# Retention in 64-token chunks, with fp32 scores on eight tiles of the array

## The chip, the cores and the metric

One Trainium2 chip, 8 cores, one program on all of them, each with 2 of the 16 batch items (512 tokens of width 128). The metric is the device time of the slowest core in microseconds. The cores exchange nothing.

## What is computed

```python
xn = _layernorm(x)                                   # x: (16, 256, 128)
# retention, 16 heads of 8
q, k, v = ((xn @ W.T).reshape(b, t, h, dh) for W in (W_q, W_k, W_v))
decay = jnp.where(diff >= 0, gammas[:, None, None] ** pow_, 0.0)   # gamma_h ** (i - j)
attn = jnp.einsum('bihd,bjhd->bhij', q, k) * decay[None] / scale
y = jnp.einsum('bhij,bjhd->bihd', attn, v)
yn = (y - mean) / jnp.sqrt(var + EPS)                # mean, var over the tokens of a head
retention = (yn.reshape(b, t, dm) * gn_weight + gn_bias) @ W_o.T
# experts: twice, 8 experts of 256 hidden
zn = _rmsnorm(z, norm_w); combine = _combine_weights(zn, w_macro, w_micro)
h = silu(einsum('td,efd->tef', zn, w1)); y = einsum('tef,edf->ted', h, w2)
z = z + einsum('ted,te->td', y, combine)             # z starts as xn
out = x + retention + z
```

Everything is fp32.

## The kernel before

**Tiling and stages.** A core holds its 512 tokens as four tiles of 128 (TI = 4, TB = 2 for an item). The expert network runs in two rounds of K = 16 steps. Step s of a round first issues the up product of hidden chunk s (`expert_up`, L434 to L445: three matmuls over 512 columns, high and low parts of weights and activations; for chunks 0 and 1 by halves in `half_up`, L447 to L467). ScalarE takes each chunk through Silu (L666). The down products of an expert (`expert_down`, L476, by `down_tile`, L471 and L473) are eight fp32 matmuls of 128 columns, and VectorE adds each of the four result tiles with its router weight (`weigh`, L798). The last two experts come in `ending` (L488) in halves, so that the next round's RMS norm can begin. Between the rounds stand, on TensorE, the value products of item 0, the transposes (L411) of the normed activations and the up products by halves, which wait for `zhi` (ScalarE, L644) and `zlo` (VectorE, L767).

**Order.** It is written out by hand. `PE_AT`, `ACT_AT`, `DVE_AT` and `POOL_AT` (L64 to L99) name for each extra piece of work the (round, step) at which each engine issues it, and `others` on each engine (L580, L698, L936, L1041) issues what is due. Each engine works its queue in order; semaphores alone tie them. The router's chain of 24 small VectorE operations (`router`, L816) is cut into 15 parts that are due in steps 0, 2 and 3. The low parts of the up weights come from `weights_low` (L759, L762) in steps 1, 3 and 5 of round one.

**Retention.** `x_transpose` (L414) and `ret_x` (L671) make xT. `ret_proj` (L510, L515) makes all queries and keys, feature by token, in the two score banks. ScalarE rounds them to high parts (L676), VectorE subtracts to low parts (`ret_parts_low`, L896) and scales the queries of the second half of the tokens with the decay (q1, L901). SP stores three copies of both in DRAM (L354 to L366) and loads them again as `kstack` (96 rows: four heads by three copies by eight features) and `qblk` (the same rows, zero outside of a head's own block, L368 to L378). GpSimd, VectorE and ScalarE zero qblk at the start (L1049, L1050, L963, L716). `ret_score` (L533, L545) then makes scores of four heads by 128 queries against 128 keys in one matmul over 96 rows with 512 columns; there are 16, eight for each item, and each waits for the mask product two before it. `ret_mask` (L913, L920) multiplies a whole bank by the decay into A. `ret_av` (L552 to L563) makes the values: 16 fp32 products a call (32 instructions), weights of 128 rows by 32 columns (one head's eight columns, the rest zeros), each on one of four column tiles. The part of earlier tokens comes through a state: keys and values per token (`ret_kv`, L517 to L525), decayed keys k0 (`ret_k0`, L904), their product (`ret_state`, L530), masked by head (L910), then times q1 (`ret_earlier`, L550). The statistics of a head's outputs: `ret_stats` (L926), GpSimd's `group_moments` and `group_affine`, a head mean on TensorE (L571), the norm on ScalarE (L695), the output product (L576) and its addition (`ret_add`, L933). Item 0's scores stand in steps 12 to 15 of round one, item 1's at the passage and in steps 4, 7 and 8 of round two, its values in step 10.

**Banks.** Eight PSUM banks: two up, two down, two score, mix and yy. mix and yy also serve as banks of transposes, keys and values, logits and outputs.

## Time and profile before

| | us |
|---|---|
| median of 3 runs | 86.1 (86.08 to 87.23) |
| the profiled execution's own time | 86.33 |
| its span, first to last instruction, slowest core | 84.7 |
| spans of the eight cores | 84.0 to 84.7 |
| granted TensorE clock, all cores | 0.998 to 1.000 |

The rows further down are of core 5, whose span is the longest. Times in them are microseconds from the span's start; means marked ns are of one instruction. PE is TensorE's matmuls, PEld its weight loads, DVE VectorE, ACT ScalarE, POOL GpSimd. An fp32 product shows as two LDWEIGHTS and two MATMUL instructions. A row of the timeline begins with the start, then comes how long the merged instructions took together. An instruction's own duration holds some time that overlaps with the next, so the pace of a series is read from start to start.

### The profile page before, as it was taken

How to read it: one execution, taken by the hardware profiler on the slowest of the kernel's cores; microseconds unless marked ns; L12 is line 12 of the kernel's file. 1: busy time of each engine (PE TensorE's matmuls, PEld its weight loads, DVE VectorE, ACT ScalarE, POOL GpSimd, SP SyncE). 2: the span in 40 equal slices, each digit the busy share in tenths (PEclk: the TensorE clock that was granted, in tenths of full speed). 3: DMA queues.
4: the chain of work that ended last, by engine and by line, in shares of the span. 5: the costliest groups of instructions: out<-in, count | busy, mean ns of one | idle time of the engine just before them, and what ended most of it. 6: DMA issues, size and time to landing. Idle time of an engine off the chain costs nothing.

```text
span 84.7 us, 2055 instructions; the slowest of 8 cores (84.0 to 84.7 us)
## 1 busy us (share of the span) xinstructions
PE 77.7 (92%) x602; PEld 67.3 (79%) x602; DVE 52.8 (62%) x184; ACT 31.9 (38%) x67; POOL 15.4 (18%) x38
## 2 busy tenths in 40 slices
PE   2999998999999979994999999999999999999970
PEld 2999875589989948892797859769899789989960
DVE  2998866988660456479887448775859521450890
ACT  3924379895223253022011225865205002525000
POOL 5988000000000000000014104265000013340000
PEclk9999999999999999999999999999999999999999
DMA  0978999632567881750000000000000000000011
GB/s 0 185 177 311 298 365 325 240 117 80 187 199 93 197 251 57 155 162 12 0 0 0 8 0 0 0 0 0 0 12 0 0 0 0 8 4 0 0 58 66
DMA packets 4538, 7.55 MB, mean 89 GB/s; under 512 B 560, under 2 KB 2736, under 8 KB 4400
## 3 DMA queue, kind: packets, MB, share of 16 engines
q1 hardware_dynamic: 4384, 7.34, 30.7%
q8 instruction: 5, 0.08, 0.5%
q10 hardware_dynamic: 144, 0.09, 0.4%
q14 instruction: 5, 0.04, 0.2%
HBM read 5.59 MB, written 1.84 MB: 88 GB/s over the span
## 4 chain that ended last, share of the span: by engine, by line
PE 66%; SPq 10%; DVE 7%; DMA 6%; issue 6%; ACT 1%; DVEq 0%; ACTq 0%
PE down L471 10%; PE down L473 10%; PE up L604 7%; DMA kstack<-query_key_parts 6%; PE up L443 5%; PE score L545 5%; PE yy L559 5%; PE up L444 4%; PE up L445 4%; SPq L358 4%; SPq L365 4%; DVE total L798 2%; SPq L373 2%; PE up L459 2%; PE up L465 2%
## 5 line engine op out<-in xcount | busy, mean ns | idle before, releaser
L666 ACT ACTIVATE hf<-up 128x512 f32<-128x512 f32 x32 | 19.0, 600 | 32.3 <-PE up L445 29.3
L471 PE MATMUL down<-w2nat,hf 128*128 128x128 f32 x112 | 21.7, 275 | 0.0
L473 PE MATMUL down<-w2nat,hf 128*128 128x128 f32 x112 | 21.7, 275 | 0.0
L471 PEld LDWEIGHTS down<-w2nat,hf 128*128 128x128 f32 x112 | 17.9, 191 | 1.2 <-issue 0.2
L473 PEld LDWEIGHTS down<-w2nat,hf 128*128 128x128 f32 x112 | 17.0, 192 | 0.0
L798 DVE SCALAR_TENSOR_TENSOR total<-down,combine_tok,total 128x128 f32<-128x128 f32 x28 | 8.1, 344 | 9.9 <-PE down L473 9.8
L443 PE MATMUL up<-zhi,w1hi 128*128 128x512 f32 x28 | 12.8, 457 | 0.3
L798 DVE SCALAR_TENSOR_TENSOR z_more<-down,combine_tok,z_more 128x128 f32<-128x128 f32 x28 | 8.1, 344 | 7.8 <-PE down L473 7.6
L920 DVE TENSOR_TENSOR A<-score,decay_sb 128x512 f32<-128x512 f32 x16 | 10.2, 681 | 1.5 <-PE score L545 1.4
L445 PE MATMUL up<-zlo,w1hi 128*128 128x512 f32 x28 | 11.0, 394 | 0.0
L444 PE MATMUL up<-zhi,w1lo 128*128 128x512 f32 x28 | 11.0, 394 | 0.0
L1000 POOL TENSOR_TENSOR rstd<-ms,hd 128x2 f32<-128x2 f32 x2 | 1.5, 750 | 37.0 <-DVE squares_dve L775 37.0
L545 PE MATMUL score<-qblk,kstack 96*128 96x512 f32 x16 | 5.8, 435 | 1.9 <-DVE A L920 1.2
L604 PE MATMUL up<-zeros 128*128 128x256 f32 x30 | 6.0, 387 | 1.6 <-DVE zeros L960 1.6
L443 PEld LDWEIGHTS up<-zhi,w1hi 128*128 128x128 f32 x28 | 5.3, 190 | 2.5 <-issue 1.9
L604 PEld LDWEIGHTS up<-zeros 128*128 128x128 f32 x30 | 5.9, 299 | 1.6 <-issue 1.6
L445 PEld LDWEIGHTS up<-zlo,w1hi 128*128 128x128 f32 x28 | 5.3, 188 | 1.2
L444 PEld LDWEIGHTS up<-zhi,w1lo 128*128 128x128 f32 x28 | 5.3, 190 | 0.7 <-issue 0.2
L545 PEld LDWEIGHTS score<-qblk,kstack 96*128 96x128 f32 x16 | 2.6, 189 | 3.3 <-issue 3.2
L559 PE MATMUL yy<-A,vpad 128*32 128x128 f32 x128 | 4.3, 276 | 0.0
L559 PEld LDWEIGHTS yy<-A,vpad 128*32 128x32 f32 x128 | 3.2, 109 | 0.5
L1049 POOL MEMSET qblk<- 96x4096 f32 x1 | 3.5, 3508 | 0.4 <-POOLq L1066 0.4
(141 smaller groups left out, 104.7 us busy)
## 6 DMA issues: line engine op xcount, KB each, us to landing
query_key_parts<-parts SPq DMA_DIRECT2D x12, 128.0 KB, 3.0
w1nat<-w SPq DMA_DIRECT2D x4, 256.0 KB, 6.4
w2nat<-w SPq DMA_DIRECT2D x4, 256.0 KB, 7.8
decay_sb<-decay SPq DMA_DIRECT2D x1, 1024.0 KB, 10.0
qblk<-query_key_parts SPq DMA_DIRECT2D x8, 96.0 KB
kstack<-query_key_parts SPq DMA_DIRECT2D x2, 384.0 KB
xin<-x SPq DMA_DIRECT2D x1, 256.0 KB, 2.9
wproj<-w_proj SPq DMA_DIRECT2D x1, 256.0 KB, 6.0
```

Of the source, the lines that this page charges most:

```text
L443: pe.matmul(o, w1hi[:, k, :], zhi[:], start=True, stop=False)
L444: pe.matmul(o, w1lo[:, k, :], zhi[:], start=False, stop=False)
L445: pe.matmul(o, w1hi[:, k, :], zlo[:], start=False, stop=True).then_inc(s_up, 1)
L471: pe.matmul(o[:, toks], hf[:, FC * e, toks], w2nat[:, FC * e, :], start=True, stop=False, skip_group_check=True)
L473: return pe.matmul(o[:, toks], hf[:, FC * e + 1, toks], w2nat[:, FC * e + 1, :], start=False, stop=True, skip_group_check=True)
L545: pe.matmul(score[n % 2][:, :], kstack[:, b, g, toks], qblk[:, :, b, g, toks], start=True, stop=True)\
L559: mm = pe.matmul(yy[32 * g:32 * g + 32, t * P:(t + 1) * P], vpad[:, b, t, g, h, :, :].rearrange("p a d -> p (a d)"), A[:, t, g, h, :], sta ...
L604: pe.matmul(up[0][:, 0:T], zeros[:, 0:P], zeros[:], start=True, stop=True)
L666: act.activation(hf[:, k, :], up[n % 2][:, :], ACT.Silu).then_inc(s_h, 1)
L798: dve.scalar_tensor_tensor(out=dst, in0=src, scalar=combine[:, e // PG, e % PG, t:t + 1], in1=dst, op0=ALU.mult, op1=ALU.add).then_inc(s_a ...
L920: dve.tensor_tensor(A[:, t, g].rearrange("p h q -> p (h q)"), score[n % 2][:, :], decay_sb[:, g, :], ALU.mult).then_inc(s_A, 1)
L1049: pool.memset(qblk[:, 0:2].rearrange("p h b g n -> p (h b g n)").bitcast(F32), 0.0)
```

## The change

- Chunks of 64 tokens (C = 4 an item) instead of 128. Heads are paired; a pair's two sides take 64 partitions each, so a score tile is 64 keys by 64 queries for each of two sides.
- Scores are fp32 from kT and a masked copy of the queries (`qmask`, four copies, each with the rows of one head of a group of 32 kept), on tiles of 32 rows by 64 columns: eight of them, four banks. A burst is two chunks: 16 products. Four bursts, in steps 8, 10, 12 and 14 of round one, hold both items' scores.
- The stores and loads through DRAM, qblk, kstack and their zeroing are gone; the decay table is 128 by 512 instead of 128 by 2048.
- The values take two heads a product (128 rows: two sides of 64 keys), 64 columns; both items' values stand after round one's ending, around the transposes.
- Three states an item instead of one, summed by VectorE; keys and values come on column tiles of 64.
- Extra work is issued in another order on each engine, and the head mean, moments, affine part and addition are done once for both items.

The core of the diff; functions whose change follows from these are left out:

```diff
-GH = 4
-G = H // GH
-COPIES = 3
+C = T // 64
+Q = T // C
+PAIRS = H // 2
+QUARTERS = 4
+QP = PAIRS // QUARTERS
+QROWS = P // QUARTERS
+STATES = C - 1
+BURST = 2
...
-    "down": ((0, 6), (0, 7), (0, 9), (0, 10), (0, 13), (0, 14),
-             (1, 7), (1, 8), (1, 10), (1, 11), (1, 13), (1, 15)),
-    "score": ((0, 12), (0, 12), (0, 13), (0, 13), (0, 14), (0, 14), (0, 15), (0, 15),
-              (0, K + 1), (0, K + 1), (1, 4), (1, 4), (1, 7), (1, 7), (1, 8), (1, 8)),
-    "values": ((0, K), (0, K), (1, 10), (1, 10)),
-    "head_mean": ((1, 3), (1, 12)),
-    "output": ((1, 8), (1, 15)),
+    "down": ((0, 6), (0, 7), (0, 9), (0, 11), (0, 13), (0, 14),
+             (1, 6), (1, 7), (1, 9), (1, 11), (1, 13), (1, 14)),
+    "score": ((0, 8), (0, 10), (0, 12), (0, 14)),
+    "head_mean": (1, 3),
+    "output": (1, 8),
...
+    "masked": (0, 3),
     "keys": ((0, 4), (0, 5)),
     "state": ((0, 6), (0, 7)),
...
+        qT = sb("qT", [P, ITEM])
+        kT = sb("kT", [P, ITEM])
+        qmask = sb("qmask", [P, 2 * QP, ITEM])
+        q1 = sb("q1", [P, BC, STATES * Q])
+        vpad = sb("vpad", [P, BC, C, QUARTERS, QP, QP, 2, DH])
+        k0 = sb("k0", [P, BC, STATES, Q, 2])
+        A = sb("A", [P, BC, C, QUARTERS, QP * Q])
+        score_bank = (score[0], score[1], mix, yy)
...
             def norm_transpose(r, n):
+                if r > 0 and n == 0:
+                    pe.wait_ge(s_A, QUARTERS * BC * C // BURST)
...
             def ret_kv(b):
+                o = kv_bank[b][:, :].rearrange("p (a c n) -> p a c n", a=2, c=C)
+                for c in range(C):
+                    toks = slice(b * T + c * Q, b * T + (c + 1) * Q)
+                    for side in range(2):
+                        rows = slice(Q * side, Q * (side + 1))
+                        if c < STATES:
+                            mm = pe.matmul(o[rows, :, c, :], xT[:, toks], wproj[:, 1:3, side::2], start=True,
+                                           stop=True, tile_position=(0, Q * side), skip_group_check=True)
...
             def ret_state(b):
-                pe.wait_ge(s_k0, b + 1)
+                pe.wait_ge(s_k0, 2 * (b + 1))
                 pe.wait_ge(s_v, V_COPIES * (b + 1))
+                for c in range(STATES):
+                    mm = pe.matmul(kv_bank[b][:, c * Q:(c + 1) * Q], k0[:, b, c].rearrange("p n s -> p (n s)"),
+                                   v0[:, b, c * Q:(c + 1) * Q], start=True, stop=True, skip_group_check=True)
+                mm.then_inc(s_state, 1)
+
+            def ret_score(n):
                 if n == 0:
+                    pe.wait_ge(s_keys, 1)
+                    pe.wait_ge(s_qmask, 2 * QP)
+                    pe.wait_ge(s_state_sb, STATES * BC)
+                wait(pe, s_A, QUARTERS * n)
+                for place in range(BURST):
+                    toks = slice((BURST * n + place) * Q, (BURST * n + place + 1) * Q)
+                    for side in range(2):
+                        for quarter in range(QUARTERS):
+                            rows = slice(QROWS * quarter, QROWS * (quarter + 1))
+                            o = score_bank[quarter][Q * side:Q * (side + 1), place * P:(place + 1) * P]
+                            mm = pe.matmul(o, kT[rows, toks], qmask[rows, side::2, toks], start=True, stop=True,
+                                           tile_position=(QROWS * quarter, Q * side), skip_group_check=True)
+                mm.then_inc(s_score, 1)
+
+            def ret_av(b):
+                if b == 0:
+                    pe.wait_ge(s_q1, BC)
+                    pe.wait_ge(s_A, QUARTERS * BC * C // BURST)
+                for c in range(C):
+                    o = yy[:, b * T + c * Q:b * T + (c + 1) * Q]
+                    if c > 0:
+                        pe.matmul(o, state[:, b, c - 1, :], q1[:, b, (c - 1) * Q:c * Q], start=True, stop=False,
+                                  skip_group_check=True)
+                    for pair in range(QP):
+                        for quarter in range(QUARTERS):
+                            mm = pe.matmul(o[QROWS * quarter:QROWS * (quarter + 1)],
+                                           vpad[:, b, c, quarter, pair].rearrange("p t s d -> p (t s d)"),
+                                           A[:, b, c, quarter, pair * Q:(pair + 1) * Q], start=(c == 0 and pair == 0),
+                                           stop=(pair == QP - 1), tile_position=(0, QROWS * quarter),
+                                           skip_group_check=True)
                 mm.then_inc(s_av, 1)
...
             def others(r, s):   # TensorE
                 for n in due(PE_AT["logits"], (r, s)):
                     logits(*divmod(n, BC))
+                for m in due(PE_AT["project"], (r, s)):
+                    ret_proj(m)
+                for b in due(PE_AT["state"], (r, s)):
+                    ret_state(b)
+                for b in due(PE_AT["keys_values"], (r, s)):
+                    ret_kv(b)
+                for n in due(PE_AT["score"], (r, s)):
+                    ret_score(n)
                 for n in due(PE_AT["down"], (r, s)):
                     expert_down(*divmod(n, WHOLE))
...
-                others(r, 0)
                 if r == 0:
                     x_transpose()
+                others(r, 0)
...
                 if r == 0:
-                    ret_av(0, 0)
-                    ret_earlier(0)
+                    ret_av(0)
                     norm_transpose(1, 0)
-                    ret_av(0, 1)
+                    ret_av(1)
...
+            def ret_masked():
+                dve.wait_ge(s_queries, 1)
+                dve.wait_ge(s_tail, 16)
+                for n in range(2 * QP):
+                    dve.tensor_scalar(qmask[:, n, :], qT[:], tail_of("own")[:, n:n + 1], None, ALU.mult)\
+                        .then_inc(s_qmask, 1)
+                for b in range(BC):
+                    dve.tensor_tensor(q1[:, b, :], qT[:, b * T + Q:(b + 1) * T], tail_of("qdecay"), ALU.mult)\
+                        .then_inc(s_q1, 1)
...
             def ret_k0(b):
                 dve.wait_ge(s_v, V_COPIES * (b + 1))
+                for side in range(2):
+                    rows = slice(Q * side, Q * (side + 1))
+                    dve.tensor_tensor(k0[rows, b, :, :, side], kv_bank[b][rows, 0:STATES * Q]
+                                      .rearrange("p (c n) -> p c n", c=STATES),
+                                      tail_of("kdecay_tok")[rows].rearrange("p (c n) -> p c n", c=STATES),
+                                      ALU.mult).then_inc(s_k0, 1)
...
+            def ret_mask(n):
+                item, first = divmod(BURST * n, C)
+                dve.wait_ge(s_score, n + 1)
+                for quarter in range(QUARTERS):
+                    dve.tensor_tensor(A[:, item, first:first + BURST, quarter, :],
+                                      score_bank[quarter][:, 0:BURST * P].rearrange("p (c n) -> p c n", c=BURST),
+                                      decay_sb[:, quarter, :].unsqueeze(1).broadcast_to([P, BURST, QP * Q]),
+                                      ALU.mult).then_inc(s_A, 1)
```

VectorE's `ret_state` now makes, for an item, one copy of 64 elements, two additions of 64 and three products of 128 with the head mask. On VectorE `others` issues, in this order: router, w1_low, state, keys, mask products, weighings, and `ret_masked` last. On ScalarE queries and keys are each one copy of 512 (as the high parts were), and the values of an item take two copies of 256 elements on 64 partitions and one of 192. VectorE zeroes k0 (768 elements) instead of its part of qblk.

## Rows read from the trace of the kernel before

**Rows 1.** The page, busy time by engine: us, share of the span, instructions.

```profile
PE 77.7 (92%) x602; PEld 67.3 (79%) x602; DVE 52.8 (62%) x184; ACT 31.9 (38%) x67; POOL 15.4 (18%) x38
```

**Rows 2.** Busy time by stage: stretch, its length, then busy us of each engine.

```profile
19.19:41.16 21.97, 20.07 (x137) 17.51 (x135) 13.05 (x38) 6.41 (x14) 0.00 (x0) 1.00 0.52 133
...
51.03:84.70 33.67, 30.93 (x264) 27.38 (x262) 18.69 (x68) 11.04 (x23) 6.88 (x27) 1.00 0.03 9
```

**Rows 3.** The score matmuls that waited (timeline), and the stretches around them.

```profile
31.75 0.70 PE L545 MATMUL score<-qblk,kstack 96*128 96x512 f32 x2 [0.62 <-DMA kstack<-query_key_parts]
...
40.22 1.06 PE L545 MATMUL score<-qblk,kstack 96*128 96x512 f32 x2 [1.16 <-DVE A L920]
...
31.00:31.75 0.75, 0.13 (x2) 0.03 (x1) 0.03 (x1) 0.65 (x2) 0.00 (x0) 1.00 0.62 216
...
38.90:40.22 1.32, 0.16 (x2) 0.03 (x1) 1.32 (x5) 0.60 (x1) 0.00 (x0) 1.00 0.02 6
40.22:41.16 0.94, 0.81 (x3) 0.37 (x3) 0.81 (x2) 0.00 (x0) 0.00 (x0) 1.00 0.00 0
```

**Rows 4.** The chain that ended last: start, us, what. One score pair of it.

```profile
34.94 0.47 PE score L545 x2
```

**Rows 5.** Timeline of TensorE in round one.

```profile
10.76 0.25 PE L430 MATMUL mix<-router_w,zlo 128*128 128x12 f32 x1
10.87 0.26 PE L428 MATMUL mix<-router_w,zhi 128*128 128x24 f32 x1
...
19.19 0.38 PE L471 MATMUL down<-w2nat,hf 128*128 128x128 f32 x2
...
20.98 0.39 PE L530 MATMUL yy<-v,k 128*128 128x128 f32 x2
21.12 0.48 PE L443 MATMUL up<-zhi,w1hi 128*128 128x512 f32 x1
```

**Rows 6.** Timeline of TensorE around the values of item 1, round two.

```profile
66.32 1.08 PE L559 MATMUL yy<-A,vpad 128*32 128x128 f32 x32
67.33 0.49 PE L550 MATMUL yy<-q,state 128*128 128x128 f32 x2
67.75 1.08 PE L559 MATMUL yy<-A,vpad 128*32 128x128 f32 x32
68.76 0.50 PE L443 MATMUL up<-zhi,w1hi 128*128 128x512 f32 x1
```

**Rows 7.** Timeline of TensorE between 44.88 and 44.93 us alone.

```profile
44.90 0.32 PE L559 MATMUL yy<-A,vpad 128*32 128x128 f32 x4
```

**Rows 8.** Timeline of VectorE in round one.

```profile
16.11 1.28 DVE L896 TENSOR_TENSOR parts<-score,parts 128x512 fp32r<-128x512 f32 x2
...
17.71 0.15 DVE L876 SCALAR_TENSOR_TENSOR rt<-rt 128x4 f32<-128x4 f32 x1
...
19.27 0.69 DVE L762 TENSOR_TENSOR w1lo<-w1nat,w1hi 128x512 fp32r<-128x512 f32 x1
19.88 0.28 DVE L906 TENSOR_TENSOR k<-yy,tl 128x128 f32<-128x128 f32 x1
20.08 0.68 DVE L762 TENSOR_TENSOR w1lo<-w1nat,w1hi 128x512 fp32r<-128x512 f32 x1
20.68 0.28 DVE L906 TENSOR_TENSOR k<-mix,tl 128x128 f32<-128x128 f32 x1
```

**Rows 9.** Groups of VectorE by line and shape: busy us, mean ns of one.

```profile
L781 DVE TENSOR_SCALAR zn<-z_more,rstd 128x128 f32<-128x128 f32 x4 | 1.0, 282 | 0.7 <-POOL rstd L1000 0.7
...
L906 DVE TENSOR_TENSOR k<-mix,tl 128x128 f32<-128x128 f32 x1 | 0.3, 281 | 0.0
```

**Rows 10.** Timeline of TensorE at the start of round two.

```profile
48.79 0.38 PE L411 MATMUL down<-hd,zn 128*128 128x128 f32 x2
49.12 0.71 PE L545 MATMUL score<-qblk,kstack 96*128 96x512 f32 x2
...
50.48 0.36 PE L465 MATMUL up<-zlo,w1hi 128*128 128x256 f32 x1
```

More of the change, by code:

```diff
@@ L79 @@
     "tanh": ((0, 2), (1, 2)),
-    "parts": ((0, 2), (0, 3)),
+    "queries": (0, 2),
+    "keys": (0, 3),
     "values": ((0, 4), (0, 5)),
-    "mean": ((1, 3), (1, 12)),
-    "norm": ((1, 6), (1, 14)),
+    "mean": (1, 3),
+    "norm": ((1, 6), (1, 7)),
 }
@@ new lines, in ret_kv @@
+                for c in range(C):
[5 more added lines that the diff above has]
+                                           stop=True, tile_position=(0, Q * side), skip_group_check=True)
+                        else:
+                            mm = pe.matmul(o[rows, 1, c, :], xT[:, toks], wproj[:, 2, side::2], start=True,
+                                           stop=True, tile_position=(0, Q * side), skip_group_check=True)
@@ new lines, in ret_head_mean, with ret_out @@
+            def ret_head_mean():
+                pe.wait_ge(s_logit_sb, 2)
+                pe.wait_ge(s_gn, 7)
+                pe.matmul(mix[:, T:T + 2 * BC], tail_of("headmean"), ghm[:].rearrange("p a b -> p (a b)"), start=True,
+                          stop=True).then_inc(s_gn_ps, 1)
+            def ret_out():
+                pe.wait_ge(s_yn, BC)
+                for t in range(TI):
+                    mm = pe.matmul(mix[:, t * P:(t + 1) * P], ynT[:, t // TB, t % TB, :], wproj[:, 3, :], start=True,
+                                   stop=True, skip_group_check=True)
@@ L702, in others @@
                     weights_high(g)
-                for m in due(ACT_AT["parts"], (r, s)):
-                    ret_parts_high(m)
+                if (r, s) == ACT_AT["queries"]:
+                    ret_queries()
+                if (r, s) == ACT_AT["keys"]:
+                    ret_keys()
                 for b in due(ACT_AT["values"], (r, s)):
                     ret_v(b)
-                for b in due(ACT_AT["mean"], (r, s)):
-                    ret_mean(b)
+                if (r, s) == ACT_AT["mean"]:
+                    ret_mean()
                 for b in due(ACT_AT["norm"], (r, s)):
@@ L792, in weigh @@
                     dve.wait_ge(s_acc, acc_of(r, e - 1, t))
-                if r > 0 and t == 0:
-                    wait(dve, s_attn, sum(last_before(at) < e for at in DVE_AT["attention"]))
+                if r > 0 and t == 0 and last_before(DVE_AT["attention"]) < e:
+                    dve.wait_ge(s_attn, 1)
                 bank_of = {LAST: ending_bank.get((e, t)), LAST - 1: ending_bank.get((e, t // TB))}
@@ L923, in ret_stats @@
-            def ret_stats(b):
-                dve.wait_ge(s_av, TB * (b + 1))
-                wait(dve, s_gn, GN_OPS * b)
-                dve.bn_stats(gst[:], yy[:, 0:T]).then_inc(s_gn_stats, 1)
-            def ret_add(b, e):
-                tiles = slice(b * TB, (b + 1) * TB)
-                dve.wait_ge(s_wo, b + 1)
+                if b == 0:
+                    dve.wait_ge(s_zero_v, 2)
+                for side in range(2):
+                    rows = slice(Q * side, Q * (side + 1))
+                    dve.tensor_tensor(k0[rows, b, :, :, side], kv_bank[b][rows, 0:STATES * Q]
+                                      .rearrange("p (c n) -> p c n", c=STATES),
+                                      tail_of("kdecay_tok")[rows].rearrange("p (c n) -> p c n", c=STATES),
+                                      ALU.mult).then_inc(s_k0, 1)
@@ L931, in ret_add, with ret_stats @@
+            def ret_stats():
+                dve.wait_ge(s_av, BC)
+                for b in range(BC):
+                    dve.bn_stats(gst[:, b, :], yy[:, b * T:(b + 1) * T]).then_inc(s_gn_stats, 1)
+            def ret_add(e):
+                dve.wait_ge(s_wo, 1)
                 dve.wait_ge(s_acc, acc_of(1, e, TI - 1))
-                wait(dve, s_attn, b)
-                dve.tensor_tensor(total[:, tiles, :], mix[:, 0:T].rearrange("p (t d) -> p t d", t=TB),
-                                  total[:, tiles, :], ALU.add).then_inc(s_attn, 1)
+                dve.tensor_tensor(total[:], mix[:, :].rearrange("p (t d) -> p t d", t=TI), total[:], ALU.add)\
+                    .then_inc(s_attn, 1)
@@ L942, in others @@
                     weights_low(g)
+                for b in due(DVE_AT["state"], (r, s)):
+                    ret_state(b)
+                for b in due(DVE_AT["keys"], (r, s)):
+                    ret_k0(b)
+                for n in due(PE_AT["score"], (r, s)):
+                    ret_mask(n)
                 for n in due(PE_AT["down"], (r, s)):
@@ L945, in others @@
                         weigh(*divmod(n, WHOLE), t)
[L946 to L957 removed]
+                if (r, s) == DVE_AT["masked"]:
+                    ret_masked()
+                if (r, s) == DVE_AT["attention"]:
+                    ret_add(last_before((r, s)))
             dve.memset(spare[:], 0.0).then_inc(s_spare, 1)
@@ new lines, in group_moments @@
+                me, ve, mo, vo = (gst[:, :, n] for n in (1, 2, 4, 5))
+                pool.wait_ge(s_gn_stats, BC)
+                pool.tensor_tensor(gsq[:, 0], me, me, ALU.mult).then_inc(s_gn, 1)
+                pool.tensor_tensor(gsq[:, 1], mo, mo, ALU.mult).then_inc(s_gn, 1)
+                pool.tensor_tensor(gsq[:, 2], ve, vo, ALU.add).then_inc(s_gn, 1)
+                pool.tensor_tensor(ghm[:, 0], me, mo, ALU.add).then_inc(s_gn, 1)
+                need(3)
+                pool.tensor_scalar(gsq[:, 2], gsq[:, 2], 2.0 / T, None, ALU.mult).then_inc(s_gn, 1)
```

317 lines of the change are left out of this document (99 added, 218 removed).

## The prediction

> **What bounds the kernel now.** I read the page's busy line first [rows 1]: TensorE is busy in 92% of the span, the next engine in 62%. Then the table by stage [rows 2]: from 19.19 to 41.16 us TensorE is busy for 20.07 of 21.97 us, and of the last 33.67 for 30.93, the rest being almost all tail after the last matmul. So the time is TensorE's work in program order plus few waits, and the change is a trade of TensorE time in three stages: first round (19.19 to 41.16), the passage between the rounds (44.90 to 51.03), second round. The removed DRAM trip is on the path only where the score matmuls wait: [rows 3] show 0.75 us from 31.00 (released by the kstack transfer), 1.32 us from 38.90 (by the mask product before), and 0.94 us for the next pair, which costs 0.47 elsewhere [rows 4]. That is 0.75 + 1.32 + 0.47 = 2.5 us, the whole price of the old waits.
>
> **TensorE prices.** In [rows 5] an instruction with only 12 or 24 columns starts 0.11 us after the one before, as do those of the down products with 128 columns (eight products, 16 instructions, fill 19.19 to 20.98). So with 128x128 weights an fp32 product (two instructions) costs 0.22 us from 128 columns down: 64 columns save nothing. Column tiles differ [rows 6]: 32 instructions on four tiles take 1.01 us. Eight rounds of four at 0.11, that is 0.88, and 0.13 for entry and exit. Four starts lie within 0.03 us [rows 7], so the tiles stream together. I take half a round's time, 0.055, for 64 columns, since only the streaming is left to bound it: the bounds are 0.027 (from 32 columns of weights by the same 0.11 per 128) and 0.11.
>
> **Start.** The zeroing of qblk on three engines goes, and VectorE zeroes the smaller k0 instead; the transposes of x now stand ahead of the router's products, which moves work and adds none. The first can only begin things earlier, the second can delay the router's chain on VectorE by the four transposes. Both end before the wait that comes next, which swallows what TensorE gains. I count nothing; the bounds are a few tenths either way.
>
> **The wait before the state products.** In the new order step (0, 6) issues state(0) ahead of down(0), and it waits for both halves of k0, at the end of a longer VectorE queue. By [rows 8]: removed are the low parts and q1, 16.11 to 17.71, 1.60 us. The router's remaining chain (17.71 to 19.27, 1.56) starts at 16.11 and ends at 17.67; w1_low(2) takes 0.61 (19.27 to 19.88), to 18.28. Then four qmask products of 512 elements at 0.60 each (the pace of w1_low, 20.08 to 20.68), to 20.68; two q1 of 192 columns, between 0.20 (128) and 0.60 (512), at 0.27, to 21.22; two k0 halves of 192, 0.54 more, to 21.76. With 0.1 for the signal, state(0) starts at 21.86. TensorE is there at about 20.0: 19.19 plus an estimate of 0.4 for each keys-and-values step, now eight products of 128 or 64 columns on two column tiles, each over four streams' time of 0.11 side by side with another. So it idles some 1.9 us, and whatever those steps cost, up to 1.3 us each, is swallowed by it. Behind it in its queue stand down(0) and all up products. Three state products at 0.22 end at 22.52, and down(0) starts at about 22.55 instead of 19.19: +3.36, less the old state product of 0.14: +3.22. state(1) costs 0.66 against 0.14: +0.52. No wait follows: VectorE's seven small operations per item (an estimate of 1.3 us, at 0.2 for 128 elements) and four weighings fit below the next down and up products, and the first score step comes at 28.2, after state(1) is done (27.3).
>
> How fast the qmask products go matters. [Rows 9] show the one operation of this kind, a one-operation tensor_scalar with a pointer scalar: 282 ns for 128 elements from SBUF, as long as the tensor_tensor L906 (281). At its pace 512 elements cost 0.60 us. The Trainium skill (VectorE: DVE Perf Modes, Mode 2×_2P) says that fp32 tensor_scalar in SBUF delivers two elements a cycle where tensor_tensor delivers one. The row doesn't show the gap; were the rule to hold here, four products would take about 1.3 us together instead of 2.4, an estimate (rival a).
>
> **Scores.** Removed in round one: four pairs of 0.47 [rows 4], 1.88 us. Added: four bursts of 16 products, 32 instructions, on eight tiles (32 rows by 64 columns) with 128 streamed columns. No row shows row tiles. Bounds: all eight together, four rounds of 0.11 plus 0.18 for entry and exit = 0.62; only the two column tiles together, 16 rounds, 1.95. I take 0.62, since the nearest row [rows 6] has every tile of its mode together. 2.48 - 1.88 = +0.60. The masks become four of 256 elements a burst, 0.34 each, 1.36 us, while at least one up and one down product (2.5 us) lie before the next burst, so the 2.5 us of old waits go. If VectorE were late there, it would first cost the overlap with a down product, not TensorE. First round: 3.22 + 0.52 + 0.60 - 2.5 = **+1.84**.
>
> **Passage.** Removed: two value blocks of 1.01 and one wide state product of 0.42 (it has drains on both sides [rows 6]). Added, for both items: per item four value blocks of 16 instructions, 4 x 0.055 + 0.13 = 0.35, and three wide state products of 64 columns, 0.42 less half a stream of 0.05 = 0.37. 4 x 0.35 + 3 x 0.37 = 2.52, twice 5.04 against 2.44: +2.60. Nothing covers it: [rows 10] show transposes, a scores pair, then the up products by halves, the last of whose kind waits for zlo until 50.48. That wait starts when the transposes end, and these come after both value blocks. The score pair that filled 0.66 of it goes, its time stays as idleness: 0. The bank wait of norm_transpose for the last mask is long fulfilled. Passage: **+2.60**.
>
> **Second round.** Removed: three score pairs, 1.41; the second values, 66.32 to 68.76, 2.44 [rows 6]; one head mean, 0.15. Four output products stand together instead of two and two: 0. The down products move a step forward; the first weighing waits for total from GpSimd as before, and TensorE needs that weighing only at down(2), which now has down(1), three up products and the four output products (5 us) before it. SP's queue holds only the output then. Behind the last up product no down product stands now: the ending's second expert may wait 0.1. Second round: 1.41 + 2.44 + 0.15 = 4.00, **-4.0**; the 0.1 I leave to the rounding.
>
> **Sum.** +1.84 + 2.60 - 4.0 = +0.4. The profiled execution took 86.33 us (span 84.7, and 1.6 around it); it lies 0.2 over the median of 86.1. 86.33 + 0.44 = 86.8, and on the median's scale 86.6.
>
> **Rivals.**
> (a) Qmask streams at double pace. Between 128 and 512 elements the pace grows from 0.20 to 0.60 us [rows 8], so 512 elements stream for 0.53 of their 0.60; half of that, four times, is 1.1 us off the wait: 85.5. Against it stands L781's row. 0.10. The rule above would make it so.
> (b) Faster: the passage and the wait both shrink. If switches between tile modes cost nothing beyond streaming, 14 drains of about 0.1 in the two value steps go, -1.4; with 0.8 off the wait (three of four masks at double pace) -2.2: 84.4. For it: the 0.13 at a block's ends is my division of 1.01. Against: the wide product with two instructions takes 0.42 where its like takes 0.22. 0.18.
> (c) Slower: the tiles of a burst are served four at a time. Place: the four score bursts; price: eight rounds of 0.11 and 0.15 = 1.03 each, +1.6: 88.2. It decides from a burst of about 0.95 us on (+1.3 over my sum passes 2%). For it: starts come in fours in [rows 7]; against: there are only four tiles in that mode. 0.15. Only two at a time: 1.95 each, +5.3: 91.9. 0.07.
> (d) Slower by a floor per instruction. Were the average of 31.6 ns in [rows 6] (1.01 us / 32) such a floor and not streaming, a burst would take 1.01 + 0.16 = 1.17 (+2.2 for four) and 16 instructions of a value block 0.51 instead of 0.22 (+2.3 for eight blocks): 91.1. It decides from some 20 ns on. The starts in [rows 7] speak against it. 0.08. The Trainium skill (TensorE: Matmul & The Clock Gate, "Wait — 56ns, not 53.3ns?") states a floor of about 25 ns from start to start, however few columns; by it the sum would be 89.4, an estimate, and the four starts within 0.03 us don't agree with it.
>
> **Numbers.** Forecast 86.6, chance 0.42. About 2% is what a measurement of this kernel can tell from no change, that is 84.4 and 87.8. Faster 0.18 (b); within 0.52 (the forecast and a); slower 0.30 (c and d). The range leaves out the pairwise case above and the best of (b) below: 84.3 to 90.0. The likeliest case alone: 85.6 to 87.6.
>
> **What would show it.** In the profile after: TensorE idle before state(0), about 1.9 us, released by k0; a qmask product of 0.6 us pace; score bursts of 0.62; value steps of 2.5 each; the second round's first router product 4.4 us later than 51.03 (+1.84 + 2.60) and the last matmul only 0.4 later. Wrong if the wait before state(0) is absent, if a burst takes over 0.95, or if a value block with 64 columns takes as long as before.

## The result, and the profile after

| | kernel before | changed kernel |
|---|---|---|
| median, us | 86.29 (86.08 to 87.23, 4 executions) | 88.94 (88.28 to 89.06, 4 executions) |
| profiled execution, us (span of its slowest core) | 86.33 (84.7) | 89.0 (87.4) |
| TensorE busy in the slowest core | 77.7 us | 79.9 us |
| bytes by DMA | 7.55 MB | 3.69 MB |

The ratio is 1.026, with an interval from 1.020 to 1.033: the changed kernel is slower. The time is 2.3 us over the forecast of 86.6, in the upper half of the stated range and outside that of the likeliest case.

The first view is the list of cores, because the page alone misleads here. Span and mean granted clock of three cores of the changed kernel:

```profile
core 0: 87.4 us, clock 0.980
...
core 3: 85.4 us, clock 1.000
...
core 5: 85.9 us, clock 1.000
```

Four of the eight cores have a mean clock of 0.98 and end at 86.7 to 87.4; the other four, at 0.996 or 1.0, end at 85.4 to 85.9. The page is of core 0, one of the four. Its rows for TensorE and its clock, in 40 slices of the span:

```profile
PE 79.9 (91%) x752; PEld 68.4 (78%) x752; DVE 52.2 (60%) x197; ACT 31.0 (35%) x65; POOL 8.4 (10%) x24
...
PEclk9999999999999999999999999965999999999999
```

The first of them answers [rows 1]: 2.2 us more TensorE time, and part of that is only a slower clock in two slices (the digits 6 and 5), two thirds of the way in. So the gap has two parts, what the work costs at the full clock, and what the clock costs. Core 5 has the full clock and was the slowest core before, so it serves for the first. By stage, as in [rows 2]:

```profile
21.15:22.33 1.18, 0.00 (x1) 0.03 (x1) 1.12 (x4) 1.06 (x3) 0.00 (x0) 1.00 0.02 7
22.33:44.04 21.71, 21.71 (x264) 18.70 (x265) 15.39 (x53) 4.78 (x8) 0.00 (x0) 1.00 0.01 2
44.04:56.39 12.35, 11.52 (x190) 9.61 (x188) 6.41 (x23) 2.39 (x8) 1.50 (x2) 1.00 0.00 1
56.39:85.90 29.51, 26.85 (x190) 24.16 (x188) 13.98 (x58) 11.29 (x22) 4.36 (x15) 1.00 0.03 10
```

Before, the three boundaries were 41.16, 51.03 and 84.70. So the first round ends 2.88 later (forecast 1.84), the passage takes 12.35 instead of 9.87, +2.48 (forecast +2.60), and the second round 29.51 instead of 33.67, -4.16 (forecast -4.0). The sum is +1.20; forecast was +0.44. The old waits inside the first round ([rows 3]) are gone: from 22.33 to 44.04 TensorE is busy all the time.

TensorE's timeline on core 5, round one:

```profile
10.85 0.78 PE L397 MATMUL yy<-hd,z_more 128*128 128x128 f32 x4
11.67 0.25 PE L408 MATMUL mix<-router_w,zhi 128*128 128x24 f32 x1
...
22.33 0.85 PE L520 MATMUL yy<-v,k 128*128 128x64 f32 x6 [1.18 <-DVE k L901]
23.02 0.44 PE L451 MATMUL down<-w2nat,hf 128*128 128x128 f32 x2
...
28.47 0.40 PE L425 MATMUL up<-zlo,w1hi 128*128 128x512 f32 x1
28.80 0.32 PE L537 MATMUL score<-qmask,kT 32*64 32x128 f32 x2
...
28.85 0.32 PE L537 MATMUL yy<-qmask,kT 32*64 32x128 f32 x1
28.96 0.27 PE L537 MATMUL score<-qmask,kT 32*64 32x128 f32 x2
...
29.18 0.28 PE L537 MATMUL score<-qmask,kT 32*64 32x128 f32 x2
...
29.42 0.50 PE L423 MATMUL up<-zhi,w1hi 128*128 128x512 f32 x1
```

The new wait is there: state(0) waits for k0 and down(0) starts at 23.02, not at 19.19 ([rows 5]). A burst is four rounds of eight tiles, 0.11 us apart after the first; eight products start within 0.05 us. It takes 0.62 from its first start to the next up product. But the up product ahead of the burst started at 28.47, and such a product normally hands over after 0.23, so the entry into the tile mode costs 0.10 more: 0.72 a burst.

The router's products begin at 11.67, behind the four transposes of x; in [rows 5] they were under way at 10.76. What this does to VectorE, on the same core:

```profile
12.80 0.26 DVE L795 TENSOR_REDUCE logit<-mix 128x48 f32<-128x96 f32 x1 [1.29 <-PE mix L410]
...
18.60 0.69 DVE L753 TENSOR_TENSOR w1lo<-w1nat,w1hi 128x512 fp32r<-128x512 f32 x1
19.21 1.67 DVE L889 TENSOR_SCALAR qmask<-qT,tl 128x512 f32<-128x512 f32 x4
20.80 0.62 DVE L892 TENSOR_TENSOR q<-qT,tl 128x192 f32<-128x192 f32 x2
21.34 0.73 DVE L901 TENSOR_TENSOR k<-yy,tl 64x192 f32<-64x192 f32 x2
```

The reduction of the logits, which started at 11.56 before the change, starts at 12.80, and the masks at 19.21 where the prediction had 18.28. The four masks then take 1.59 (19.21 to 20.80), 0.40 each, not 0.60.

Not all of these 1.24 us come from the new order. The four transposes take 0.82 (10.85 to 11.67), but this core also ends its half steps 0.34 later than before (10.85 against 10.51, where the router's products began). In the changed kernel the cores reach this place at different times: the first router product starts between 11.04 and 11.81 on the eight cores, before the change between 10.49 and 10.78. What precedes a row must therefore be looked at before rows of two kernels are compared.

The passage, TensorE of core 5:

```profile
47.88 0.43 PE L553 MATMUL yy<-A,vpad 128*32 128x64 f32 x16
48.24 0.43 PE L549 MATMUL yy<-q,state 128*128 128x64 f32 x2
48.61 0.43 PE L553 MATMUL yy<-A,vpad 128*32 128x64 f32 x16
...
54.15 0.38 PE L391 MATMUL down<-hd,zn 128*128 128x128 f32 x2
55.25 0.36 PE L439 MATMUL up<-zhi,w1hi 128*128 128x256 f32 x1 [0.71 <-ACT zhi L631]
55.44 0.27 PE L442 MATMUL up<-zhi,w1lo 128*128 128x256 f32 x1
55.84 0.36 PE L445 MATMUL up<-zlo,w1hi 128*128 128x256 f32 x1
...
56.39 0.18 PE L408 MATMUL mix<-router_w,zhi 128*128 128x24 f32 x1
```

A value block of 16 instructions and a wide product both take 0.36 to 0.37 (starts 47.88, 48.24, 48.61), against 1.01 and 0.42 in [rows 6]. Then TensorE idles for 0.71 us on zhi and some 0.28 more ahead of the last kind: 55.44 to 55.84 is 0.40 where a half step is 0.12 long.

And here the clock falls. Windows of two microseconds: length, busy time (PE first), then the clock (the first column after POOL's). First core 0, then core 1 of the same execution:

```profile
54.00:56.00 2.00, 1.17 (x9) 0.79 (x7) 0.69 (x2) 0.47 (x1) 0.00 (x0) 1.00 0.04 8
56.00:58.00 2.00, 2.00 (x14) 1.90 (x15) 0.81 (x5) 1.08 (x2) 1.23 (x7) 0.89 0.00 0
58.00:60.00 2.00, 2.00 (x7) 1.54 (x6) 1.27 (x9) 1.02 (x4) 0.00 (x0) 0.50 0.00 0
```

```profile
54.00:56.00 2.00, 1.17 (x9) 0.88 (x8) 1.15 (x3) 0.52 (x2) 0.00 (x0) 1.00 0.00 0
56.00:58.00 2.00, 2.00 (x15) 1.83 (x14) 0.84 (x7) 1.20 (x3) 1.24 (x7) 1.00 0.03 8
58.00:60.00 2.00, 1.90 (x9) 1.27 (x9) 1.47 (x10) 1.80 (x7) 0.35 (x2) 1.00 0.00 0
```

Both cores have the same 1.17 us of work in the two microseconds of the gap. Core 0 drops to half shortly after (0.50, which is 1.2 of its 2.4 GHz), and in 58 to 60 starts 7 products where core 1 starts 9. Core 1 never drops. In this execution the four slow cores all drop here, and nowhere else.

### The profile page after: what moved, and what is told of

Its sections match the earlier page's. It is cut to its first block, busy times and chain, and to the rows that moved or that the text cites. A ratio compares the mean times of both kernels' runs of the same rounds, so it can differ in the third digit from the quotient of the medians.

```text
span 87.4 us, 2274 instructions; the slowest of 8 cores (85.4 to 87.4 us)
## 1 busy us (share of the span) xinstructions
PE 79.9 (91%) x752; PEld 68.4 (78%) x752; DVE 52.2 (60%) x197; ACT 31.0 (35%) x65; POOL 8.4 (10%) x24
## 2 busy tenths in 40 slices
DMA packets 2298, 3.69 MB, mean 42 GB/s; under 512 B 240, under 2 KB 880, under 8 KB 2288
## 4 chain that ended last, share of the span: by engine, by line
PE 73%; DVE 9%; DMA 6%; issue 5%; ACT 2%; SPq 0%; DVEq 0%; ACTq 0%
PE down L451 14%; PE down L453 14%; PE up L423 8%; PE up L424 6%; PE up L425 6%; DMA w1nat<-w 6%; PE yy L553 3%; PE yy L549 3%; PE score L537 2%; PE up L439 2%; PE up L445 2%; DVE qmask L889 2%; PE up L451 1%; DVE total L789 1%; PE mix L408 1%
## 5 line engine op out<-in xcount | busy, mean ns | idle before, releaser
L423 PE MATMUL up<-zhi,w1hi 128*128 128x512 f32 x28 | 14.1, 502 | 0.8 <-DVE w1lo L753 0.6
L424 PE MATMUL up<-zhi,w1lo 128*128 128x512 f32 x28 | 11.6, 416 | 0.0
L425 PE MATMUL up<-zlo,w1hi 128*128 128x512 f32 x28 | 11.5, 412 | 0.0
L553 PE MATMUL yy<-A,vpad 128*32 128x64 f32 x128 | 3.4, 225 | 0.0
L624 ACT ACTIVATE w1hi<-w1nat 128x512 fp32r<-128x512 f32 x4 | 2.5, 629 | 2.6 <-DMA w1nat<-w 2.6
L753 DVE TENSOR_TENSOR w1lo<-w1nat,w1hi 128x512 fp32r<-128x512 f32 (+1 forms) x5 | 2.9, 584 | 0.9 <-ACT w1hi L624 0.8
L933 DVE TENSOR_TENSOR A<-score,decay_sb 128x256 f32<-128x256 f32 x8 | 3.0, 419 | 0.7 <-PE yy L537 0.7
L758 DVE SCALAR_TENSOR_TENSOR zlo<-down,hd,zhi 128x256 fp32r<-128x256 f32 x2 | 1.0, 483 | 3.8 <-ACT zhi L631 3.8
L439 PE MATMUL up<-zhi,w1hi 128*128 128x256 f32 x8 | 2.5, 318 | 0.7 <-ACT zhi L631 0.7
```

The costliest lines, as they stand in the source:

```text
L423: pe.matmul(o, w1hi[:, k, :], zhi[:], start=True, stop=False)
L424: pe.matmul(o, w1lo[:, k, :], zhi[:], start=False, stop=False)
L425: pe.matmul(o, w1hi[:, k, :], zlo[:], start=False, stop=True).then_inc(s_up, 1)
L439: pe.matmul(o, w1hi[:, k, :], zhi[:, cols], start=True, stop=False, skip_group_check=True)
L553: mm = pe.matmul(o[QROWS * quarter:QROWS * (quarter + 1)], vpad[:, b, c, quarter, pair].rearrange("p t s d -> p (t s d)"), A[:, b, c, quar ...
L753: dve.tensor_tensor(w1lo[:, cols, :], w1nat[:, cols, :], w1hi[:, cols, :].bitcast(F32), ALU.subtract)\
```

## The experiments

Nine runs, on three chips. On these chips the kernel before, too, often ran with some cores below the full clock, so its median there was 87.25, 87.91 and 89.25 us and a ratio against it says too little. The table therefore goes by core, over all executions of a kernel but one (of "values twice", said there): how many cores had a mean clock of 0.981 or less ("fallen"), and the median span of those at 0.995 or more ("full"). A core between the two counts as neither. Differences in the last column below some 0.5 us are not read: which cores are full differs from row to row.

| kernel | chip | median, us | fallen cores | full cores, us |
|---|---|---|---|---|
| before, profiled execution | first | 86.33 | 0 of 8 | 84.3 |
| changed | first | 88.94 | 11 of 32 | 85.8 |
| before | A | 87.25 | 75 of 184 | 84.3 |
| changed again | A | 88.89 | 9 of 48 | 85.9 |
| masks late | A | 89.13 | 10 of 48 | 85.4 |
| logits first | A | 88.39 | 21 of 96 | 85.2 |
| transposes early | A | 86.99 | 0 of 96 | 84.3 |
| before | B | 87.91 | 47 of 184 | 84.2 |
| gap filled | B | 87.70 | 0 of 96 | 85.7 |
| values twice | B | 89.0 | 0 of 40 | 86.8 |
| masks and scores late | B | 87.19 | 15 of 96 | 84.5 |
| all four moves | B | 84.79 | 0 of 48 | 82.9 |
| before | C | 89.25 | 52 of 88 | 84.2 |
| all four moves again | C | 86.24 | 45 of 88 | 82.7 |

The kept traces show two kinds of fall. One is that of the result: a single core goes down to 0.50 or little more between 56 and 62 us. The other takes all four cores of one die to 0.81 for some microseconds, between 68 and 76 us on chip A and between 62 and 74 on chip C, while TensorE is busy all the time, as here in core 0 of the transposes-early kernel:

```profile
70.00:72.00 2.00, 2.00 (x16) 1.96 (x15) 0.23 (x1) 0.87 (x2) 0.00 (x0) 0.81 0.00 0
```

On chip A the second kind appears in cores 0 to 3 of all four kernels with a kept trace; it alone gives mean clocks of 0.986 to 0.989 there and of 0.978 or 0.979 on chip C, so it counts as fallen in some rows of the table and not in others. Cores 4 to 7 of that chip are free of it in these traces, and there the first kind can be counted alone.

**The changed kernel again**, with no edit, beside the three that follow.

> The changed kernel once more, beside the kernel before, as the base of the next three. In its profile four cores of eight had a granted clock of 0.980 over the run, half clock for some 3.7 us from about 57.8 us on, and spans of 86.7 to 87.4; the others 0.996 to 1.000 and 85.4 to 85.9. Theory one (the clock fall belongs to the change): again two or more cores of nearly every execution show 0.98, and the kernel before shows none; ratio 1.02 to 1.035. Rival (chance of one call's chips): no core falls, and the ratio is 1.015 (85.7 against 84.4 us).

Measured: 88.89 us, ratio 1.016 (1.007 to 1.025); full cores 85.9 against 84.3. The work costs 1.6 us here, 1.5 in the first comparison (85.8 against 84.3), and the fallen cores are again later than the full ones. But the kernel before did not stay free of falls, as theory one had it: 75 of its 184 cores are fallen, and the ratio is that of the rival. That a slower clock adds to the cost of the change is so in the first comparison, and not shown on this chip.

**Masks late.** The masks and q1 go two steps back, so that state(0) no longer waits for them.

```diff
-    "masked": (0, 3),
+    "masked": (0, 5),
...
                 if b == 0:
                     dve.wait_ge(s_zero_v, 2)
+                    dve.wait_ge(s_tail, 16)
```

> The masked queries and q1 on VectorE are made at the end of step (0, 5) instead of (0, 3), behind the products of k0. Theory one (state(0) waits because k0 stands behind them): TensorE's wait of 1.2 us before L520 goes, time 1.0 to 1.3 us less than the changed kernel. Rival (VectorE only moves the wait: the states or the first score burst, which needs the masked queries, come late): the wait is found before the first score burst or at down(2), and less than 0.4 us is gained.

Measured: 89.13 us, ratio 1.017 (1.008 to 1.025). TensorE of core 4:

```profile
20.41 0.82 PE L520 MATMUL yy<-v,k 128*128 128x64 f32 x6
...
27.98 0.33 PE L537 MATMUL score<-qmask,kT 32*64 32x128 f32 x2 [1.05 <-DVE state L910]
```

state(0) starts 1.3 earlier than in the changed kernel on this chip (21.70) and without a wait, and the first score burst then waits 1.05 for VectorE; the up product behind it starts at 28.60 against 28.79. The wait was only moved. It is not the masks' place that costs, but that VectorE's whole queue of this stretch must end before the first burst.

**Logits first.** The router's products go ahead of the transposes of x again.

```diff
-                if r == 0:
-                    x_transpose()
                 others(r, 0)
+                if r == 0:
+                    x_transpose()
```

> The router's products stand ahead of the transposes of x again, as before the change. Theory one (the router chain on VectorE began 1.2 us later, 12.80 instead of 11.56 us, and its low weights and k0 with it): the first reduction is back at about 11.7, the wait before up product 4 (0.61) goes and k0 comes 0.8 to 1.0 earlier; 0.8 to 1.2 us less than the changed kernel. Rival (the chain is paced by ScalarE's tanh and the first loads, not by the logits): less than 0.3 us.

Measured: 88.39 us, ratio 1.009 (1.004 to 1.015). TensorE of core 4:

```profile
10.56 0.17 PE L408 MATMUL mix<-router_w,zhi 128*128 128x24 f32 x1
...
12.99 0.67 PE L495 MATMUL score<-xT,wproj 128*128 128x512 f32 x1 [0.28 <-ACT xT L658]
```

The logits start at 10.56 instead of 11.04 and state(0) at 21.58 instead of 21.70, which looks like 0.1 us. But here this core ended its half steps at 10.56, in the changed kernel at 10.23. Counted from there, state(0) comes after 11.02 us instead of 11.47: the order gives 0.45. It moves the logits by 0.81 (11.04 less 10.23); the rest is lost on the way, in VectorE's router chain:

```profile
11.62 0.26 DVE L795 TENSOR_REDUCE logit<-mix 128x48 f32<-128x96 f32 x1 [0.42 <-PE mix L410]
...
14.36 0.17 DVE L846 TENSOR_SCALAR rt<-rt 128x16 f32<-128x16 f32 x1 [0.37 <-ACT rt L646]
```

The chain now waits 0.37 for ScalarE, whose small operations stand in its queue behind xT, and xT is late because its transposes are. So the rival was right in kind, but the order still gives more than its 0.3. The full cores' median is 0.7 lower than the changed kernel's, and the intervals of the two ratios overlap.

**Transposes early.** The second transposes of the passage go ahead of item 1's values, so that zhi is made under them.

```diff
                 half_up(r, 1, 0)
-                if r > 0:
-                    norm_transpose(r, 1)
                 half_up(r, 0, 1)
...
                     norm_transpose(1, 0)
+                    norm_transpose(1, 1)
                     ret_av(1)
```

> The transposes of the second half of the tokens for round two are issued before the values of item 1 instead of after the first half's up products. Theory one (the half clock after the passage comes from the idle stretch in which the up products wait for zhi and zlo, 54.4 to 55.8): that idleness, 0.9 us, is gone and no core falls to 0.98; the slowest core gains 0.9 + 1.5 = 2.4 us. Rival (the sparse work of the values on narrow tiles, 48 to 53 us, makes it fall): the idleness goes, 0.9 us is gained, but some cores still show 0.98 and the slowest is 1.5 us over the others.

Measured: 86.99 us, ratio 0.996 (0.991 to 1.002), 1.9 under the changed kernel. Core 4, TensorE's timeline and a window of the passage:

```profile
50.30 0.44 PE L391 MATMUL mix<-hd,zn 128*128 128x128 f32 x2
50.58 0.38 PE L391 MATMUL down<-hd,zn 128*128 128x128 f32 x2
...
54.97 0.17 PE L408 MATMUL mix<-router_w,zhi 128*128 128x24 f32 x1
```

```profile
54.00:56.00 2.00, 2.00 (x19) 2.00 (x18) 0.40 (x2) 1.09 (x2) 1.24 (x7) 1.00 0.03 8
```

No idle time is left in the passage, and no core of 96 is fallen. From the first value block to the first router product it is 7.21 us (47.76 to 54.97) against 8.50 in the changed kernel on the same core (47.25 to 55.75): 1.3 us by the work alone. The full cores' median fell by 1.6. On cores 4 to 7 of this chip, where only the first kind of fall is seen, 5 of 24 are fallen in the changed kernel, 5 of 24 with the masks late, 12 of 48 with the logits first, and 0 of 48 here. On cores 0 to 3 the second kind goes on: 46 of the 96 cores have a mean clock between 0.984 and 0.990, so the time still isn't that of full cores.

**Gap filled.** Five idle products of 256 columns after the second transposes, into a bank that nobody reads then, tell whether the fall needs TensorE's idleness: they fill the gap without shortening the wait.

```diff
                 if r > 0:
                     norm_transpose(r, 1)
+                    for _ in range(5):
+                        pe.matmul(score[1][:, 0:T], zeros[:, 0:P], zeros[:], start=True, stop=True)
```

> The changed kernel with five matmuls of zeros (256 columns, into score bank 1, results unused) behind the transposes of the second half at the passage, where TensorE idles 0.7 to 0.8 us; nothing else moves. Theory one (that idleness lets single cores fall to half clock for up to 3.7 us afterwards): no core shows a stretch at half clock; undisturbed cores keep their time (85.3 to 86), the median falls by 1 to 1.5 us against the changed kernel. Rival one (the narrow-tile work of the values does it): single cores still fall, no gain. Rival two (turn_early gained only the idle time): no gain either.

Measured: 87.70 us, ratio 1.009 (1.004 to 1.014). Core 4:

```profile
53.62 0.83 PE L605 MATMUL score<-zeros 128*128 128x256 f32 x5
54.58 0.36 PE L439 MATMUL up<-zhi,w1hi 128*128 128x256 f32 x1
```

```profile
54.00:56.00 2.00, 1.76 (x14) 1.41 (x13) 1.15 (x3) 0.76 (x2) 0.17 (x2) 1.00 0.00 0
```

The half steps resume no earlier (54.58, against 54.61 in the changed kernel), the full cores stand at 85.7 as before, and no core of 96 is fallen or in between. The changed kernel itself didn't run on this chip; one that keeps the gap did ("masks and scores late"), and 15 of its 96 cores are fallen. That ties the fall to the gap. In its median the kernel is 1.2 us faster than the changed one (88.9 to 87.7), by work that computes nothing, but these are medians of two chips.

**Values twice.** With the transposes early, item 1's values are computed twice (the second result replaces an equal first one): 2.5 us more of narrow tiles with no idleness behind. If the fall came from long narrow-tile work and not from the gap, it should come back.

```diff
                     norm_transpose(1, 1)
+                    ret_av(1, done=False)
                     ret_av(1)
```

> turn_early with the values of item 1 computed twice in a row at the passage (same result): 2.5 us more of narrow-tile work with its mode switches, no new idleness. Theory one (idleness, not sparse work, makes the clock fall): no core at half clock, time 2.5 us over turn_early, which also prices a value step. Rival (sparse work does it): single cores at half clock again, up to 4 us over turn_early.

Measured: 89.0 us, ratio 1.022 (1.013 to 1.030). Its profiled execution was disturbed as a whole (261 us, with two cores at a mean clock of 0.58 and 0.55) and is left out, so no view of it is shown. In the five others all 40 cores were full, at 86.3 to 87.5, 2.5 above the transposes-early kernel (on the other chip): the price of one item's values, and no fall. So in these 40 cores narrow-tile work alone did not drop the clock. Whether the gap would, without narrow-tile work ahead of it, no run shows.

**Masks and scores late.** The masks as above, and each burst one step later, so that it asks for the masks when they exist.

```diff
-    "score": ((0, 8), (0, 10), (0, 12), (0, 14)),
+    "score": ((0, 9), (0, 11), (0, 13), (0, 15)),
...
-    "masked": (0, 3),
+    "masked": (0, 5),
```

> mask_late with the four score bursts one step later (9, 11, 13, 15). mask_late moved the wait: state(0) started at once, but the first burst then waited 1.05 us for VectorE's states. Theory one (the wait goes when both the masked queries and the burst stand later): no wait of TensorE over 0.3 us between 20 and 44 us, undisturbed cores 1.1 us faster than in the changed kernel. Rival (VectorE's queue is full through step 9 and the wait moves on, or the last burst in step 15 delays the ending, which needs its score bank): under 0.4 us.

Measured: 87.19 us, ratio 0.997 (0.991 to 1.004); full cores at 84.5, 1.4 under the changed kernel, with a wait of 0.35 left at the first burst, over the 0.3 that theory one allowed, and one of 0.6 for the low weights ahead of it, which the changed kernel has too. Both ends had to move together. Fifteen of 96 cores fell all the same, as the passage's gap is still there; core 2:

```profile
52.00:54.00 2.00, 1.34 (x24) 1.01 (x12) 0.00 (x0) 0.47 (x1) 0.00 (x0) 1.00 0.00 0
...
56.00:58.00 2.00, 2.00 (x7) 1.61 (x7) 1.43 (x9) 0.72 (x2) 0.57 (x3) 0.57 0.04 8
```

**All four moves** (masks late, scores late, logits first, transposes early), each edit as above.

> All four moves together: masked queries after k0, bursts one step later, logits ahead of the transposes of x, transposes of the second half ahead of the values of item 1. If they add up on an undisturbed core: 1.1 + 0.1 + 0.9 = 2.1 us under the changed kernel, and no half clock: 1.5 us under the changed kernel's median besides. That is 85.3 to 85.8 in a chip on which the kernel before takes 87.25, faster than both. Rival (the router chain, not k0, bounds the next steps): 0.5 to 1 us less of that gain.

Measured: 84.79 us, ratio 0.975 (0.967 to 0.982). Two lines of its page:

```profile
PE 78.0 (94%) x752; PEld 67.4 (81%) x752; DVE 52.1 (63%) x197; ACT 31.0 (37%) x65; POOL 8.5 (10%) x24
...
PEclk9999999999999999999999999999999999999998
```

The cores' spans are 82.4 to 83.8, none is fallen. The interval leaves open whether the gain passes 2%. The full cores gain 3.0 (85.9 to 82.9); the parts measured alone are 1.6 (transposes), 1.4 (masks and scores) and 0.45 (logits, on one core), so they nearly add up. TensorE's wait of 0.6 for the low weights is gone here, and one of 0.3 for xT has come. A second look at it on another chip:

> The same kernel as the one with all four moves, against the kernel before on whatever chip comes. If the time was the work's, no core is at a mean clock of 0.98, the cores' spans lie at 82.4 to 83.8 us and the ratio at 0.97 to 0.985. If it was one chip's bad runs of the kernel before (87.9 us in median there, against 86.3 beside the changed kernel), the time stays 84.8 and the ratio is 0.98 to 0.99; over 0.99 would mean that the gain was not real.

Measured: 86.24 us beside 89.25 for the kernel before, a ratio of medians of 0.966 without an interval, since all cores of one die were below the full clock with either kernel. With the four moves it is the second kind of fall: cores 0 to 3 at 0.81 between 62 and 74 us, TensorE busy 2.00 of every 2.00. The full cores stand at 82.7 against 84.2. The gain at the full clock, 1.3 to 1.5 us, came out on two chips; the expectation that no core would fall did not hold there.

## Why the prediction missed

The likeliest case was 85.6 to 87.6 and the result 88.94, so the forecast itself was off, though the range held the time. That is luck more than insight: its upper part was there for score tiles served four at a time and for a floor per instruction, and neither came true. None of the three signs that were named for being wrong appeared either. By the prediction's steps:

- **Start: "both end before the wait that comes next ... I count nothing."** This step failed. The transposes of x did not end in a wait of TensorE; they stand ahead of the router's products, and the router's chain is the head of the VectorE queue that the new wait ends. A step that is moved ahead of a chain's first link is paid where the chain ends. The chain began 1.24 us late and the masks 0.93 late. Undoing the order gave back 0.45 at state(0), because xT, and with it ScalarE's part of the chain, is then late. Another 0.34 is the later start of core 5, which the prediction did not have either.
- **The wait before state(0).** The mechanism was right, the size off by 0.47: 23.02 for down(0) against 22.55. TensorE's own idleness was 1.18 and not 1.9, since it came to this place at 21.15 and not at 20.0; as the prediction said, the wait swallows that. The terms are 0.93 later masks, 0.81 less for the masks, 0.22 more for the k0 halves (0.76 for two, sized 0.54) and 0.13 more for the signals.
- **The masks' pace.** It was read wrong, and rival (a) had the pace right: it took 0.81 us off the wait, where (a) had 1.1. The changed kernel's groups show why; VectorE by line and shape, core 0:

```profile
L889 DVE TENSOR_SCALAR qmask<-qT,tl 128x512 f32<-128x512 f32 x4 | 1.7, 481 | 0.0
...
L772 DVE TENSOR_SCALAR zn<-z_more,rstd 128x128 f32<-128x128 f32 x4 | 1.0, 283 | 0.7 <-POOL rstd L1011 0.7
```

  From 128 to 512 elements this operation grows by 198 ns, 0.52 ns an element; the tensor_tensor of 512 elements takes 0.68 to 0.69 against 0.28 for 128 ([rows 8]), 1.04 ns an element. At 128 elements the two are equal, 282 and 281 ([rows 9]), because the faster one has the larger fixed part (about 0.22 against 0.15). One size told nothing of the pace. The Trainium skill (VectorE: DVE Perf Modes, Mode 2×_2P) has two elements a cycle for an fp32 tensor_scalar in SBUF and one for a tensor_tensor; 0.52 against 1.04 ns an element agrees with it.
- **Scores.** All eight tiles run together, as taken; rivals (c) and (d) are out. The entry, 0.10 a burst, was left out: 0.4 of the 0.57 us by which the stretch behind down(0) is longer than forecast. The floor of about 25 ns from start to start that the Trainium skill gives (TensorE: Matmul & The Clock Gate, "Wait — 56ns, not 53.3ns?") doesn't agree with these rows, and the rows decide: eight starts on eight tiles lie within 0.05 us.
- **Old waits.** Gone, as forecast: no wait between 22.33 and 44.04.
- **Passage.** A value step of one item was forecast at 2.52 and took 2.54 (47.88 to 50.42), and the passage as a whole was right within 0.12; rival (b), free switches between tile modes, is out. What failed is "its time stays as idleness: 0". As a difference it was right. But a gap filled with a scores pair and the same gap with 0.71 us left empty are not the same: behind the empty one the clock fell in four of the eight profiled cores, and a third of the cores of the first chip are fallen (11 of 32). On those a span is 1.0 us longer (86.8 against 85.8), and 2 to 4 of the 8 cores were fallen in each of the four executions there, while the time is that of the slowest core. This is a missing term of about 1.1 us, as large as what the work was over its forecast, and no rival named it.
- **Second round.** -4.16 against -4.0: right.

In sum: 1.5 us of the 2.65 between the medians are work at the full clock (85.8 against 84.3), where 0.44 was forecast, and about 1.1 are the clock. The gap is a cause of the first kind of fall, shown by filling it and by closing it: all nine falls to about a half in the kept traces lie between 56 and 62 us, in kernels that have it. Why one core falls and its neighbour with the same idle time does not is open. What brings the second kind, 0.81 on a whole die without any gap, no run here tests. The kernel before has fallen cores on all three chips as well, 10 of 92 among cores 4 to 7 of chip A; no trace of it with a fallen core was kept, so where it loses them is open, and so is how much the clock adds to the difference between the two kernels beyond the first chip.

## What to carry to other kernels

Follow each chain to its head before a moved step is called free: what counts is not whether the next wait of the same engine swallows it, but whether it stands ahead of a link of the chain that ends that wait. Compare rows of two kernels from a common point, as cores can start at different times. When filler work leaves a gap, the gap can have a second price, the clock behind it; read the clock by core and in windows, and move independent work into the gap, or even work that computes nothing. Never judge a pace from one size: two sizes separate the fixed part from the part for each element.

## What the hardware showed that was not expected

- The clock fell to half on single cores after 0.71 and 0.28 us of idleness between 54.15 and 55.84, behind the value work of 47.88 to 53.33; after the 1.18 us of idleness that end at 22.33, behind products of the whole array, it stayed full on all eight profiled cores. A fall costs about 1.0 us on its core.
- A whole die can stand at a granted clock of 0.81 for several microseconds while TensorE is busy 2.00 of every 2.00 us: cores 0 to 3 on chips A and C, cores 4 to 7 of the same executions not.
- Products on eight tiles of 32 rows by 64 columns start about 7 ns apart (eight within 0.05 us) and stream together; a round of eight takes 0.11 us, and entering this tile mode costs 0.10.
- A wide fp32 product of two instructions with 64 columns takes 0.36 to 0.37 between narrow blocks, as long as a block of 16 narrow instructions, and 0.22 among its like.
